# Counting alone in the first stage of a graph attention kernel, with the projections moved into the ranking stage

### What does this kernel compute?

```python
q = (x @ q_w.T + q_b).reshape(n, 8, 16)
k = (x @ k_w.T + k_b).reshape(n, 8, 16)
v = (x @ v_w.T + v_b).reshape(n, 8, 16)
row, col = src, dst
scores = einsum('ehd,ehd->eh', q[row], k[col]) / sqrt(16)
scores = scores + edge_attr @ eb_w.T + eb_b
exp_scores = exp(scores - segment_max(scores, row)[row])
attn = exp_scores / (segment_sum(exp_scores, row)[row] + 1e-10)
out = segment_sum(attn[..., None] * v[col], row).reshape(n, 128)
out = out @ out_w.T + out_b
y = layernorm(x + out)
```

### Which lines change?

`prepare` no longer projects. It counts in rounds of 8 steps; DVE makes all high one-hots and the low ones of 5 steps, ACT the low ones of the 3 others by a Square and a Relu (1 - (iota - lo)^2, cut at 0), into 8 buffers for the high, 5 and 3 for the low ones. It also turns the low keys once and stores them in DRAM, in bf16. In `rank` the low one-hots are all ACT's: 8 Squares of 128x128 with a bias of each tile and one Relu of 128x1024 for the upright ones, a Square and a Relu of 128x1024 on keys that a DMA broadcasts to all partitions (256 KB a step) for the turned ones; TensorE's 8 transposes and ACT's copy out of PSUM go. The projections follow there, one bucket every two steps: TensorE's transpose and two matmuls, biases and remainders on DVE, rounding on ACT, loads and stores by SP. The zeroing of `acc` goes from POOL to ACT, and so do two of the copies into `meta`.

```diff
-            pool.memset(acc[:], 0.0)
...
+        @block.scalar
+        def _(act):
+            act.wait_ge(filled, 4)
+            for m in range(2):
+                act.activation(acc[:, m].rearrange("p b w -> p (b w)"), c["ones"][:, 0:1].broadcast_to([P, B * W]),
+                               ACT.Identity, scale=0.0)
+            act.wait_ge(idx_in, 32)
+            act.wait_ge(rest_in, 32)
+            act.copy(r["meta"][:, :, 0], src_c[:])
+            act.copy(r["meta"][:, :, 2], dst_c[:])
...
             then(dve.tensor_scalar(low[:], low[:], 1.0, None, ALU.add))
             dve.tensor_copy(r["lo"][:], low[:])
-            dve.tensor_copy(r["meta"][:, :, 0], src_c[:])
+            dve.tensor_scalar(r["neg_lo"][:], low[:], -1.0, None, ALU.mult)
             dve.tensor_copy(r["meta"][:, :, 1], low[:])
-            then(dve.tensor_copy(r["meta"][:, :, 2], dst_c[:]))
...
+    R = 8
+    ours = [v for v in range(R) if v not in (1, 4, 6)]
+    theirs = [1, 4, 6]
...
+            sp.wait_ge(lo_kept, 1)
+            sp.dma_start(lo_dram[0:full * P, :].rearrange("(j p) e -> p j e", p=P), lo_cols[:, 0:full, :]).then_inc(lo_out, 16)
+            sp.dma_start(lo_dram[full * P:CI, :], lo_cols[0:left, full, :]).then_inc(lo_out, 16)
+            sp.wait_ge(lo_out, 32)
...
+            def step(k, v):
+                pe.wait_ge(hot_ready, R * k + v + 1)
+                if v in theirs:
+                    pe.wait_ge(hot_of_ready, len(theirs) * k + theirs.index(v) + 1)
                 for t in range(G):
-                    mm = pe.matmul(cnt_ps[:, 0:BC], hot_lo[:, u, :, t], hot_hi[:, u, :, t], start=False, stop=False)
+                    lo = hot_lo[:, ours.index(v), :, t] if v in ours else hot_of[:, theirs.index(v), t, :]
+                    mm = pe.matmul(cnt_ps[:, 0:BC], lo, hot_hi[:, v, :, t], start=False, stop=False)
                 mm.then_inc(hot_used, 1)
...
+            for j in range(full + 1):
+                n = P if j < full else left
+                mm = pe.transpose(lo_ps[0:n, j, :], r["lo"][:, j * P:j * P + n], c["identb"][:])
+            mm.then_inc(lo_turned, 1)
...
+            in_rounds(pe, step, SI // R, R)
...
+            def square(k, i):
+                v = theirs[i]
+                if not first(k):
+                    act.wait_ge(hot_of_ready, len(theirs) * (k - 1) + i + 1)
+                for t in range(G):
+                    ins = act.activation(off2[:, i, t, :], c["iota_r"][:], ACT.Square,
+                                         bias=r["neg_lo"][:, ds((R * k + v) * G + t, 1)])
+                ins.then_inc(squared, 1)
+            def hot(k, i):
+                act.wait_ge(squared, len(theirs) * k + i + 1)
+                if not first(k):
+                    act.wait_ge(hot_used, R * (k - 1) + theirs[i] + 1)
+                act.activation(hot_of[:, i], off2[:, i], ACT.Relu, bias=1.0, scale=-1.0).then_inc(hot_of_ready, 1)
+            def step(k, i):
+                square(k, i)
+                if i > 0:
+                    hot(k, i - 1)
+                if i == len(theirs) - 1:
+                    hot(k, i)
+            act.wait_ge(lo_turned, 1)
+            act.copy(lo_cols[:, 0:full, :], lo_ps[:, 0:full, :])
+            act.copy(lo_cols[0:left, full, :], lo_ps[0:left, full, :]).then_inc(lo_kept, 1)
+            in_rounds(act, step, SI // R, len(theirs))
...
+            def step(k, v):
+                s = R * k + v
+                at = ds(s * G, G)
                 if not first(k):
...
+                    dve.wait_ge(hot_used, R * (k - 1) + v + 1)
+                if v in ours:
+                    dve.tensor_tensor(hot_lo[:, ours.index(v)], c["iota_g"][:], bcast(r["lo"][:, at], 1, P), ALU.is_equal)
+                dve.tensor_tensor(hot_hi[:, v], c["iota_g"][:, 0:BC, :], bcast(r["hi"][:, at], 1, BC), ALU.is_equal
+                                  ).then_inc(hot_ready, 1)
+            in_rounds(dve, step, SI // R, R)
...
-        hot_lo = sb("hot_lo", [P, 4, G, P], BF16)
+        lo_rows = sb("lo_rows", [P, 4, G, P], BF16)
+        off2 = sb("off2", [P, G, P], BF16)
+        off2_t = sb("off2_t", [P, G, P], BF16)
+        hot_lo = sb("hot_lo", [P, 2, G, P], BF16)
...
-            sem, ("picked_ready", "slotf_ready", "slot_ready", "bits_ready", "joined", "rows_ready", "meta_kept", "table_ready"))
...
+            tile = lambda dram, b: dram[ds(b * BN, BN), :]
+            def load_lo(k, v):
+                s = 4 * k + v
+                if not until(k, v, 4):
+                    sp.wait_ge(squared_t, s - 3)
+                    sp.sem_inc(c["carrier"], 1)
+                rows = lo_dram[ds(s * G, G), :].rearrange("(a t) e -> a (t e)", a=1)
+                sp.dma_start(lo_rows[:, v].rearrange("p t e -> p (t e)"), rows.broadcast_to([P, G * P])).then_inc(lo_in[v], 16)
...
+            def load_x(k, v):
+                b, i = bucket(k, v), v // 2
+                if not until(k, v, 4):
+                    sp.wait_ge(x_turned, b - 1)
+                    sp.sem_inc(c["carrier"], 1)
+                if fixed(k) and b == B - 1:
+                    sp.dma_start(x_rows[1:1 + N - b * BN, i, :], x[b * BN:N, :]).then_inc(x_in[i], 32)
+                else:
+                    sp.dma_start(x_rows[1:65, i, :], tile(x, b)[0:64]).then_inc(x_in[i], 16)
+                    sp.dma_start(x_rows[65:P, i, :], tile(x, b)[64:BN]).then_inc(x_in[i], 16)
...
+                sp.wait_ge(q_added, b + 1)
+                sp.sem_inc(c["carrier"], 1)
+                if fixed(k) and b == B - 1:
+                    sp.dma_start(kv_dram[b * BN:N, :], kv_out[1:1 + N - b * BN, i, :]).then_inc(kv_stored[i], 16)
+                else:
+                    sp.dma_start(tile(kv_dram, b)[0:64], kv_out[1:65, i, :]).then_inc(kv_stored[i], 16)
+                    sp.dma_start(tile(kv_dram, b)[64:BN], kv_out[65:P, i, :]).then_inc(kv_stored[i], 16)
+            def step(k, v):
+                load_lo(k, v)
+                load_edges(k, v)
+                if v % 2 == 0 and among(bucket(k, v)):
+                    load_x(k, v)
+                if v % 2 == 1:
+                    store_kv(k, v)
+            sp.wait_ge(table_ready, 1)
...
+                pe.wait_ge(hot_ready, s + 1)
+                pe.wait_ge(lo_ready, s + 1)
...
+                    mm = pe.matmul(table[:, t + 1:, :], hot_lo[:, u, t, :], bcast(hot_hi[:, v, t, :], 1, G - t),
...
+            def turn_x(k, v):
+                b, i = bucket(k, v), v // 2
+                pe.wait_ge(x_in[i], 32 * (k + 1))
+                if not until(k, v, 2):
+                    pe.wait_ge(q_added, b)
+                pe.transpose(project_ps[:, 0:P], x_rows[:, i, :], c["ident"][:]).then_inc(x_turned, 1)
+            def project(k, v):
+                pe.wait_ge(x_kept, bucket(k, v) + 1)
+                pe.matmul(project_ps[:, P:P + 2 * D], x_t[:], c["w_kvq"][:, 0:2 * D], start=True, stop=True)
+                pe.matmul(project_ps[:, P + 2 * D:], x_t[:], c["w_kvq"][:, 2 * D:], start=True, stop=True).then_inc(projected, 1)
             def step(k, v):
-                if not last(k, v):
-                    turn_lo(*ahead(k, v))
                 count_up(k, v)
...
+                if among(bucket(k, v)):
+                    if v % 2 == 0:
+                        turn_x(k, v)
+                    else:
+                        project(k, v)
...
-            def keep_lo(k, v):
-                s = 4 * k + v
-                act.wait_ge(lo_turned, s + 1)
+            def lo_hots(k, v):
+                s, u = 4 * k + v, v % 2
+                if not until(k, v, 1):
+                    act.wait_ge(lo_kept, s)
+                for t in range(G):
+                    ins = act.activation(off2[:, t, :], c["iota_r"][:], ACT.Square, bias=r["neg_lo"][:, ds(s * G + t, 1)])
+                ins.then_inc(squared, 1)
+                act.wait_ge(lo_in[v], 16 * (k + 1))
+                act.activation(off2_t[:], lo_rows[:, v], ACT.Square, bias=c["neg_row"][:, 0:1]).then_inc(squared_t, 1)
+                act.wait_ge(squared, s + 1)
+                if not until(k, v, 2):
+                    act.wait_ge(next_ready, s - 1)
+                act.activation(hot_lo[:, u], off2[:], ACT.Relu, bias=1.0, scale=-1.0).then_inc(lo_ready, 1)
+                act.wait_ge(squared_t, s + 1)
                 if not until(k, v, 4):
                     act.wait_ge(slots_ready, s - 3)
-                act.copy(hot_lo_t[:, v], turn_ps[:]).then_inc(lo_kept, 1)
+                act.activation(hot_lo_t[:, v], off2_t[:], ACT.Relu, bias=1.0, scale=-1.0).then_inc(lo_kept, 1)
...
+            def keep_x(k, v):
+                b = bucket(k, v)
+                act.wait_ge(x_turned, b + 1)
+                if not until(k, v, 2):
+                    act.wait_ge(projected, b)
+                act.copy(x_t[:], project_ps[:, 0:P]).then_inc(x_kept, 1)
+            def part0(b, i):
+                act.wait_ge(q_added, b + 1)
```

(86 more changed lines are left out.)

176 lines of the change are left out of this document (70 added, 106 removed).

### What does the profiler show before the change?

The page is one execution under the profiler, slowest core; times in us unless marked ns, Lnnn a source line. Parts: engine busy times, 40 slices in busy tenths (PEclk is TensorE's granted clock), DMA queues, the critical chain, the costliest instruction groups (busy, mean ns, idle before and its releaser), DMA issues. The chain is left out here.

```text
span 3551.2 us, 55353 instructions
## 1 busy us (share of the span) xinstructions
PE 2071.9 (58%) x15474; PEld 1578.8 (44%) x15475; DVE 1775.5 (50%) x4796; ACT 1041.4 (29%) x2145; POOL 1888.0 (53%) x1841
## 2 busy tenths in 40 slices
PE   5876666666767666663455555554455555545524
PEld 4764545444555444542344334443344344434413
DVE  6764434443444434441455555554555555455584
ACT  0012212211222222221244334443344444334413
POOL 4216656566566666665554554444545544455454
PEclk9997767776777776775566666666666666666655
DMA  4121111111111111110222222222222322222423
GB/s 170 47 59 47 47 40 46 40 40 40 46 46 46 46 40 40 46 40 18 81 82 71 75 76 68 71 69 70 75 71 71 79 72 70 68 75 72 66 43 84
DMA packets 143801, 218.08 MB, mean 61 GB/s; under 512 B 40177, under 2 KB 100511, under 8 KB 143485
## 3 DMA queue, kind: packets, MB, share of 16 engines
q0 software_dynamic: 70528, 133.75, 14.7%
q1 hardware_dynamic: 60203, 74.08, 7.1%
q10 hardware_dynamic: 13018, 9.60, 1.1%
HBM read 188.81 MB, written 28.48 MB: 61 GB/s over the span
## 5 line engine op out<-in xcount | busy, mean ns | idle before, releaser
L1032 POOL DMA_INDIRECT attend_kv<-kv_rows,attend_rec x880 | 855.0, 972 | 828.4 <-DVE attend_wv L1277 564.9
L695 POOL DMA_INDIRECT sorted_records<-rank_record,rank_row x832 | 865.0, 1040 | 567.6 <-DVE rank_row L887 313.8
L1093 PE MATMUL attend_sum_ps<-attend_wv,attend_hot 128*128 128x136 f32 x1760 | 361.6, 372 | 253.8 <-issue 205.7
L1061 PE MATMUL attend_q_ps<-q,attend_hot_t 128*128 x2640 | 326.3, 245 | 268.8 <-issue 263.3
L1093 PEld LDWEIGHTS attend_sum_ps<-attend_wv,attend_hot 128*128 128x128 f32 x1760 | 323.0, 267 | 286.5 <-issue 283.9
L1061 PEld LDWEIGHTS attend_q_ps<-q,attend_hot_t 128*128 128x128 bf16 x2640 | 224.7, 104 | 346.9 <-issue 303.0
L864 DVE COPY rank_record<-meta 128x24 int32 (+1 forms) x104 | 19.9, 192 | 640.2 <-remote 491.8
L1159 ACT ACTIVATE attend_off<-attend_lo_ps,attend_neg_row 128x512 bf16<-128x512 f32 x220 | 150.1, 682 | 602.3 <-remote 539.3
L764 PE MATMUL rank_bias_ps<-rank_edges_t,w_eb 128*64 128x128 f32 x1664 | 257.9, 309 | 38.8 <-issue 37.8
L1239 DVE TENSOR_TENSOR acc<-attend_sum_ps,acc 128x136 f32 x880 | 220.6, 295 | 90.5 <-remote 55.4
L1248 DVE TENSOR_TENSOR attend_prod<-attend_q_ps,attend_kv 128x512 f32<-128x512 f32 x220 | 142.5, 683 | 232.8 <-remote 201.3
(11 more groups left out here) (263 smaller groups left out, 4064.2 us busy)
## 6 DMA issues: line engine op xcount, KB each, us to landing
rank_edges<-in_edge_attr SPq DMA_DIRECT2D x103, 512.0 KB
attend_kv<-kv_rows,attend_rec POOLq DMA_INDIRECT x880
sorted_records<-rank_record,rank_row POOLq DMA_INDIRECT x832
sorted_records<-prepare_blank POOLq DMA_DIRECT2D x8, 888.0 KB, 12.0
attend_rec<-sorted_records SPq DMA_DIRECT2D x110, 64.0 KB
merge_rows<-prepare_zero POOLq DMA_DIRECT2D x2, 1800.0 KB, 24.3
kv_rows<-prepare_kv_out ACTq DMA_DIRECT2D x9, 320.0 KB
finish_add<-merge_rows SPq DMA_DIRECT2D x1, 2880.0 KB, 15.1
```

What stands on the lines that cost most here:

```text
L695: pool.indirect_dma_start(rec_dram[:, :], bass.IndirectOffsetOnAxis(ap=row[:, v, t:t + 1], axis=0), record[:, v, t, :], None).then_inc(sca ...
L1032: pool.indirect_dma_start(kv[:, v, t, :], None, kv_dram[:, :], bass.IndirectOffsetOnAxis(ap=rec[:, v, t, H + 2:H + 3], axis=0)).then_inc(k ...
L1061: mm = pe.matmul(q_ps[:, q, t, :], hot_t[:, u, 4 * q + t, :], q3[:, ds(bucket[4 * q + t], 1), part, :], start=(part == 0), stop=(part == 2))
L1093: mm = pe.matmul(sum_ps[:, bank, i * W:(i + 1) * W], hot[:, u, t, :], wv[:, v % 4, t, :], start=True, stop=True)
```

### How long did it take before?

| quantity | value |
| --- | --- |
| time, median of 3 | 3567.47 us (3564.44 to 3572.34) |
| the profiled execution | 3552.98 us, its span 3551.2 us |
| busy share of the span | PE 58%, DVE 50%, ACT 29%, POOL 53% |
| `prepare` in DVE's timeline | 32.88 to 231.3 us |
| `rank`: start of its first DVE instruction | 246.04 us |
| `rank`: scatters issued between 240 and 1640 us | 813 of 832 |
| `rank`: DVE low one-hots 128x1024 (L612) | 104 of 1.216 us |
| `rank`: ACT copy of turned low one-hots (L806) | 104 of 1.012 us |
| `rank`: POOL waits for DVE's row numbers (L887) | 313.8 us between 240 and 1640 us |
| ACT Relu 128x512 from SBUF in `attend` (L1168) | 0.617 us |
| DVE tensor_scalar 128x832 in `constants` (L205) | 0.59 us |
| mean granted TensorE clock, 240 to 1640 us | 0.73 of full |

### Faster or slower?

Run time went up by 1.1%.

The changed kernel takes 3609.93 us (median, 3589.38 to 3613.41) against 3567.62 us: 1.011 of the kernel before (95% interval 1.0092 to 1.0127), so it is 1.1% slower. The forecast was 3490 us with 3400 to 3585 us as its range. Up to 23 us of what is read from them by stage is spread between executions.

What follows compares the result with a forecast made beforehand. The prediction took ScalarE to bound counting after the change and TensorE's supply of instructions to bound ranking. Its sum was 3567 - 55 (start) - 8 (cast) - 15 (ranking) = 3489 us, given as 3490 us, range 3400 to 3585 us.

Steps and rivals of the forecast that it cites:

- The start of the kernel: Counting before ranking: without projections ScalarE becomes slowest, 115 to 165 us against 198 us; saves 30 to 75 us, likeliest 55.
- The cast beside POOL's memset: First cast of the constants, 9.85 us while GpSimd zeroes acc; moving the zeroing to ScalarE gives 8 us back.
- Ranking: Ranking stage, about 1,430 us: fewer transposes and less DVE work against ScalarE's one-hots and added DMA; nearly even, gain 15 us.
- The rival named in the prediction: Ranking: ScalarE's chain and added DMA lengthen each step by 1 us, 104 us in all, about 3610 us; slower had chance 0.18.
- TensorE's supply of instructions: Ranking: said to hold the 13.8 us step; 5 matmuls in 2 us without a named wait, against 31 in good stretches.

### Why was the prediction wrong?

The forecast was 3490 us, the measured time 3610 us, against 3568 us before. The main cause: in the ranking stage ACT copies the turned x out of PSUM only behind 5.3 us of low one-hots, and TensorE, in order, stands at the projection until then; 315 us of idle time ahead of 50 projections. With that copy moved ahead of the one-hots, and nothing else changed, the kernel took 0.994 of the kernel before instead of 1.011, so this place in the order alone is 1.7%, more than the whole loss of 1.1%. The two ratios come from two chips; on one and the same chip, with the DMA of the low keys doubled in the kernel compared, the move was worth 47 us or 1.3%. The second cause is the upright low one-hots that ACT took over: given back to DVE as well, they brought the kernel to 0.981, which would be 3499 us here, 9 us from the forecast.

Step by step:

- **The start of the kernel, forecast 30 to 75 us and likeliest 55 us plus 8 us: right, a little small.** The prediction said that counting without projections would be set by ACT at 9 to 12.6 us a round. The counts were copied out at 154.7 us instead of 231.1 us, 76 us earlier. `prepare` is 65 us of it. ACT's small Squares came every 0.30 us, 16 in 4.78 us, in the lower half of the estimate of 0.25 to 0.4 us, and a round took 9.9 us, as the same place in two rounds shows:

```profile
63.37 4.78 ACT L409 ACTIVATE prepare_off<-iota_r,neg_lo 128x128 bf16<-128x128 bf16 x16
...
73.23 4.78 ACT L409 ACTIVATE prepare_off<-iota_r,neg_lo 128x128 bf16<-128x128 bf16 x16
```

- **The cast beside POOL's memset, forecast 8 us: right.** It took 9.85 us with POOL zeroing `acc` and 0.59 us with ACT doing so, and the stage `prepare` began 11 us earlier. POOL's memset ran from 4.54 to 15.96 us, and the slow cast ended 0.46 us behind it. The Trainium skill, "SBUF — State Buffer", section "SBUF: two separate sides", says that GpSimd and a VectorE operation in a two-port mode share one pair of SBUF ports as an exclusive lock, and that the one that starts second waits for the whole instruction of the other. These numbers agree with that; the trace names neither the lock nor the mode in which the cast ran.
- **Ranking, forecast as nearly even with a gain of 15 us: wrong, and this is the step that failed.** It took 130 us more from its first to its last scatter (1531 against 1401 us), and 94 us more on two of the chips of the experiments (1548 us with the key DMA doubled, 1454 us for the kernel before). The prediction set ACT's 5 to 6 us of one-hots, in order between two steps' copies, against the work that TensorE and DVE lose, and called them nearly even. It had no term at all for TensorE standing in order at the projection until ACT's copy of x is done. The stage is not set by the sums of work: POOL's scatters take 1.34 us each with their issue before and 1.25 us after, 1112 and 1040 us for 832 of them, and what comes on top is the time that POOL waits for the row numbers of the next step. It waited 49 times before and 87 times after, 6 us each time. Within the stretch that is 209 us more; 66 us came back as the scatters shortened from 1.04 to 0.96 us, 7 us in the issue, and 6 us in a single wait for a record that only the kernel before had.
- **What made the row numbers late.** First, the place of the x copy: 47 to 62 us of the kernel's time, by the comparison on one chip and by the two ratios, and 50 of the 94 us of ranking. Second, ACT's upright one-hots: with the x copy moved, taking them off ACT and giving them to DVE brought the kernel from 0.994 to 0.981 of the kernel before and the stage from 1498 to 1453 us, that of the kernel before (1454 us, on another chip); leaving them on ACT as idle work beside DVE's cost 0.9% again (0.990, 1486 us). DVE's instruction alone, idle, left the time as it was (0.993). Doubling the key DMA changed nothing that shows (1.007 against 1.011, one run). With no projection in ranking at all, but all low one-hots on ACT, the stretch was still 1470 us, no shorter than in the kernel before.
- **Two parts are not settled.** Idle work of 3.4 us a step on ACT cost 0.9% in the changed kernel with the x copy moved and its upright one-hots on DVE, but 4.5 us a step of it cost the kernel before nothing (1.000). The difference may lie in what stands behind it in ACT's order, which was not tried. And of the 283 us that TensorE no longer stood at the projection, 33 to 50 us reached the end of ranking; in the trace its idle time without a named releaser rose from 370 to 477 us and nearly as many matmuls were busy for 978 instead of 901 us. Why is open.
- **The rival named in the prediction had the right sum, in part by luck.** It gave about 3610 us: a start shorter by 63 us and ranking longer by 104 us, 1 us a step, by ACT's chain and the added DMA. In the traces the start was 76 us shorter and ranking 130 us longer. It was right that ACT's chain costs the time, but it did not name the one copy that TensorE waits for, which is the larger part, and the DMA had no part that shows.
- **"TensorE's supply of instructions" was a wrong name for what was seen.** The prediction took 5 matmuls in 2 us, with nothing named that TensorE waits for, as the limit of ranking. Such stretches are real. But with the scatters left out of the kernel before, the row numbers of ranking came within 638 us instead of 1385, with TensorE busy 300 us of 300 at the full clock. So the scatters bring the stretches about, directly or by what waits on them. The trace of the kernel before, with its scatters, agrees. POOL stands still from 999.11 us until the scatter below; TensorE is slow in the first part of that time, with no DMA moving, and then busy without a break (the columns are the stretch, then the busy time and count of PE, PEld, DVE, ACT and POOL, the granted clock, DMA share and GB/s):

```profile
1000.00:1002.00 2.00, 0.87 (x5) 0.55 (x5) 0.23 (x3) 0.48 (x2) 0.00 (x0) 0.50 0.00 0
1002.00:1005.00 3.00, 3.00 (x20) 2.20 (x19) 2.86 (x11) 1.34 (x2) 0.00 (x0) 0.50 0.00 0
```

```profile
1005.38 0.97 POOL L695 DMA_INDIRECT sorted_records<-rank_record,rank_row  x1 [6.27 <-DVE rank_row L887]
...
1033.95 1.82 POOL L695 DMA_INDIRECT sorted_records<-rank_record,rank_row  x1 [0.30 <-issue]
```

  Over 55 such pauses of POOL in ranking, TensorE was busy for 46 and 38% of the first and the second us, and for 89% or more of each us from the third on; over the rest of the stage it was 62%. That a scatter is running is not enough to slow it, though: the second line is a scatter of 1.82 us beside a DVE one-hot, and 31 matmuls ran in 2 us there. In the 61 scatters of the kernel before that took over 1.5 us, 12 matmuls started each us, against 6 in all of them. The page of the kernel after also lists what code was loaded in the whole run:

```profile
q8 instruction: 25, 0.41, 0.0%
q14 instruction: 28, 0.23, 0.0%
```

  53 packets and 0.64 MB for 58,146 instructions executed, 4 of the packets in the 1300 us from 300 to 1600 us: too few for the loading of code to pace ranking. The Trainium skill, "Runtime: NRT & Kernel Launch", section "Instruction fetch mechanics", says that code is fetched in blocks of 16 KiB; 0.41 MB in 25 packets on q8 (16.4 KB each) agrees with that, 0.23 MB in 28 on q14 (8.2 KB each) does not.

### What carries over to other kernels?

When work moves to an engine with idle time, ask of each small result that another in-order engine waits for where it now stands in the queue: the 0.25 us copy behind 5.3 us of one-hots cost 1.3 to 1.7% of the kernel. Put such a copy ahead of the long work that is made early for later steps. Expect only a part of a wait that is removed to reach the end: 315 us of idle TensorE became 32, and the kernel gained 47 to 62 us. Where a stage is a chain of DMA issues, don't sum the engines' loads; add up, from the first issue to the last, the issues, the gaps between them and the time that the issuing engine stands still. The number of its waits alone misleads: with the copy moved it was 90 instead of 87 and the kernel faster, and with an idle DVE one-hot added it fell to 67 and the time stayed.

### What did the runs show of the hardware?

- With POOL's scatters the other engines progress much more slowly, although the scatters move little (832 of 128 rows of 64 bytes, 6.8 MB in 1401 us, or 5 GB/s). The same matmuls, transposes and copies took 6.2 us a step without them and 13.8 us with them, at a granted clock of 1.00 against 0.73. While POOL pauses, TensorE is busy for 89% or more of each us from the third on. Which path they share was not found.
- A DVE one-hot of 128x1024 in bf16 beside the scatters lengthens some of them: 34 to 61 of the 832 take over 1.5 us with it in each step and none without, and their mean is 1.01 to 1.04 us against 0.96 us.
- The kernel before took 3568 us in the first comparison and 3620, 3630 and 3621 us on the three chips of the experiments, 1.5 to 1.8% more. Between its two traces 52 of 71 us are in ranking, where POOL waits longer for row numbers.
